# A vision tower: set-up order, denominators in four quadrants, column-wise tokens and ScalarE's order, changed together

### Which function is being tuned?

```
h = conv8x8(norm(concat(x, lu, ru, ld, rd)) * gamma + beta)     # 64 x 169 x 128
q' = exp(q proj); k' = exp(k proj); ctx = k'^T v                # 8 heads of 64
h = h + (q' ctx / (q' sum(k') + 1e-6)) Wout + bout              # on layernorm(h)
h = h + sum over top 2 of 8 experts: gate * W2(silu(W x) * V x) # on layernorm(h)
```

### Which lines change?

The diff cut to its core. The images' loads come first, on two queues (SyncE's and ScalarE's), and gamma and beta come through GpSimd's with all five planes side by side in 65 partitions; each constant has its own semaphore. The padding columns of `raw44` are gone: the normalisation of the shifted images is in two pieces, and the pads are written once per group. Tokens are numbered by patch columns, `(x y)` instead of `(y x)`, in `patches`, `bT`, the token ids and the output stores, which become eight for a pair instead of four. The denominators' sums go to four quadrants of 32 partitions with 86 columns each. Six scatters of a pair move from after the routing to the start of the next step. On ScalarE `image_sums` follows the keys' exponentials, and `image_squares` follows the copy to `xT`.

```diff
-PLACES = [(0, 0, 0, HEAD), (1, 0, TOK, HEAD), (2, 0, HEAD, TAIL), (2, 64, TOK + HEAD, TAIL)]
+COLS, ROWS = divmod(HEAD, NP1)
+PLACES = [run for i in range(2) for run in (
+    (i, 0, i, 0, COLS, 0, NP1), (i, COLS * NP1, i, COLS, 1, 0, ROWS),
+    (2, 64 * i, i, COLS, 1, ROWS, NP1 - ROWS), (2, 64 * i + NP1 - ROWS, i, COLS + 1, NP1 - COLS - 1, 0, NP1))]
+SUMS = 32
+PART = TOK // 2 + 2
+FIRST = [(0, 0), (TOK // 2, 2)]
...
-        mm = piece(16 * (D + HEADS)).rearrange("p (s i j n) -> p s i j n", s=2, i=2, j=4)
+        mm = piece(16 * (D + SUMS)).rearrange("p (s i j n) -> p s i j n", s=2, i=2, j=4)
...
         def _(sp):
+            sp.wait_ge(s("pads_zero"), 2)
+            load_inner(sp, 0, range(GI // 2, GI))
+            sp.dma_start(cst[:], const[:, 0:NKEPT]).then_inc(s("const_in"), 16)
+            sp.dma_start(wc_raw, convw.rearrange("e (g c) y x -> e g (c y x)", g=5)).then_inc(s("wc_in"), 16)
...
+            load_rows(sp, 0)
...
-                    for ch, row, first, rows in PLACES:
-                        sp.dma_start(out[bass.ds(m * PT + first, rows)], h2[row:row + rows, k % 2, ch]).then_inc(s(f"h2_out{k % 2}"), 16)
+                    image = out[bass.ds(m * PT, PT)].rearrange("(i y x) d -> i x y d", i=2, y=NP1)
+                    for ch, row, i, x0, nx, y0, ny in PLACES:
+                        sp.dma_start(image[i, x0:x0 + nx, y0:y0 + ny], h2[row:row + nx * ny, k % 2, ch]
+                                     ).then_inc(s(f"h2_out{k % 2}"), 16)
...
                 def broadcast(j):
                     for i in range(2):
-                        t = pe.matmul(bank[(7, 1)[j % 2]][:, (TOK + 1) * i:(TOK + 1) * (i + 1)], pick_head[:, i, j], rparts[:],
-                                      start=True, stop=True)
+                        for hf, (first, skip) in enumerate(FIRST):
+                            at = (TOK + 1) * i + first + skip
+                            t = pe.matmul(bank[(7, 1)[j % 2]][:, at:at + PART - skip], pick_head[:, i, j], rparts[0:104, hf, skip:],
+                                          start=True, stop=True)
...
                     for j in range(4):
-                        for i in range(2):
-                            t = pe.matmul(bank[7][32 * i:32 * i + HEADS, 0:TOK], mm[:, pc, i, j, D:],
-                                          qf[:, pc, j, TOK * i:TOK * i + TOK], start=(j == 0), stop=(j == 3))
+                        for hf, (first, _) in enumerate(FIRST):
+                            for i in range(2):
+                                quad, n_ = 32 * (2 * hf + i), PART - hf
+                                t = pe.matmul(bank[7][quad:quad + SUMS, 0:n_], mm[:, pc, i, j, D:],
+                                              qf[:, pc, j, TOK * i + first:TOK * i + first + n_], start=(j == 0), stop=(j == 3))
...
-                        dst = patches[:, par, q].rearrange("p b (y x) -> p x b y", y=NP1)
+                        dst = patches[:, par, q].rearrange("p b (x y) -> p x b y", y=NP1)
...
-                    ve.tensor_scalar(dsum[:], bank[7][0:40, 0:TOK], 1e-6, None, ALU.add).then_inc(s("dsum_ready"), 1)
+                    ve.tensor_scalar(dsum[:], bank[7][:, 0:PART], 1e-6, None, ALU.add).then_inc(s("dsum_ready"), 1)
...
-                    for r in (0, 32):
-                        t = ve.tensor_copy(rparts[r:r + HEADS, 0:TOK], rden[r:r + HEADS])
+                    for u in range(2):
+                        t = ve.tensor_copy(rparts[64 * u:64 * u + 64, u, 0:PART], rden[64 * u:64 * u + 64])
...
-                if fr and k == 0:
-                    image_sums(g + 1)
                 if b:
                     at_least(ac, s("g_done"), 2 * mb)
                     for ch in range(NCH):
...
                 if fr and k == 0:
-                    image_squares(g + 1)
+                    image_sums(g + 1)
                 if a:
                     ac.wait_ge(s("xt_done"), n + 1)
                     at_least(ac, s("k_mm"), NCH * (n - 1))
                     ac.copy(xT[:, pc, 0], bank[3][:, 0:NCH * 128]).then_inc(s("xT_high"), 1)
+                if fr and k == 0:
+                    image_squares(g + 1)
...
+            load_inner(ac, 0, range(GI // 2))
+            load_edges(ac, 0)
+            copy_edges(0)
+            image_squares(0, 0)
+            image_norm(0, 1)
+            image_norm(0, 0)
+            ac.wait_ge(s("beta_in"), 16 * 5)
...
+                if a and n > 3:
+                    wait_alone(po, setup_met, (s("sloti_ready"), md), (s("w1_ready"), md))
+                    scatter(range(NCH), 1 - pd)
+                late = n + 1 < NPAIR
...
-                if d:
+                if d and not late:
                     wait_alone(po, setup_met, (s("sloti_ready"), md + 1))
                     scatter((1, 2))
```

More of the change, by code:

```diff
@@ L300, in tokens, with load_rows @@
         TURN = {1: [None, None, 0, 1], 2: [None, None, 2, 3], 3: [4, 5, 6, None]}
-        NRAW = 3 * GI + 4
-        NSMALL = 11
-        setup_met = (s("small_in"), 16 * NSMALL)
+        NRAW, NRAW0 = GI + 2, GI
+        setup_met = (s("const_in"), 16)
+        def load_rows(eng, g):
+            for b in range(GI):
+                img = x[bass.ds(GI * g + b, 1)].rearrange("b c y x -> (b c) y x")
+                eng.dma_start(raw0[NP1 * b:NP1 * (b + 1)], img.rearrange("c (y k) x -> y c k x", k=PATCH)
+                              ).then_inc(s("raw0_in"), 16)
@@ new lines, in load_inner, with load_edges @@
+        def load_inner(eng, g, images_):
+            for b in images_:
+                img = x[bass.ds(GI * g + b, 1)].rearrange("b c y x -> (b c) y x")
+                eng.dma_start(raw44[NP2 * b + 1:NP2 * b + NP1], img[:, HALF:S - HALF].rearrange("c (y k) x -> y c k x", k=PATCH)
+                              ).then_inc(s("raw_in"), 16)
+        def load_edges(eng, g):
+            imgs = x[bass.ds(GI * g, GI)]
+            for p0, k0, y0 in ((0, HALF, 0), (NP1, 0, S - HALF)):
+                eng.dma_start(raw44[p0:R1:NP2, :, k0:k0 + HALF], imgs[:, :, y0:y0 + HALF]).then_inc(s("raw_in"), 16)
@@ L345, in _ @@
+            sp.dma_start(selr, const[:, NKEPT:]).then_inc(s("sel_in"), 16)
+            sp.dma_start(tokid[:], const[:, SEG["tok"][0]:SEG["tok"][1]]).then_inc(s("tok_in"), 16)
+            def load_group(g):
+                at_least(sp, s("norm_done"), 3 * g)
+                load_rows(sp, g)
+                load_inner(sp, g, range(GI))
+                load_edges(sp, g)
+            sp.wait_ge(s("const_in"), 16)
             pad = K("padrow").rearrange("p (a n) -> p a n", a=2)
@@ L404, in _ @@
[L404 to L441, removed]
@@ L451, in front_piece @@
             def front_piece(G, f, at_bank=0, ahead=0):
-                pe.wait_ge(s("norm_done"), 2 * G + 1 + max(1 - kind for kind, _, _ in PIECES[f]))
+                pe.wait_ge(s("norm_done"), 3 * G + 2 + max(1 - kind for kind, _, _ in PIECES[f]))
+                pe.wait_ge(s("pads_normal"), 2 * (G + 1))
                 at_least(pe, s("front_evac"), NPIECE * G + f - ahead)
@@ L462, in front_piece, with turn_maps @@
                 t.then_inc(s("front_t"), 1)
-            image_stats(0)
-            for f in range(NPIECE):
-                front_piece(0, f, f % 4, 3)
-                if f < 3:
-                    beta(f + 2)
-            pe.wait_ge(s("beta_copied"), 5)
+            def turn_maps(o_, t, half):
+                for px in range(*HALVES[half]):
+                    at = 5 * NP1 * (px - HALVES[half][0])
+                    q = pe.transpose(o_[:, at:at + 5 * NP1], patched[t][:, px], ident[0:5 * NP1, 0:5 * NP1])
+                return q
@@ new lines, in _ @@
+            pe.wait_ge(s("const_in"), 16)
+            pe.wait_ge(s("gamma_patched"), 1)
+            for half in range(2):
+                turn_maps(bank[5 + half], 0, half).then_inc(s("gamma_mm"), 1)
+            image_stats(0)
+            pe.wait_ge(s("wc_in"), 16)
+            for g in range(4):
+                mm_ = pe.transpose(bank[1][:, 128 * g:128 * g + 128], wc_raw[:, g], ident)
+            mm_.then_inc(s("wc_mm"), 1)
+            pe.transpose(bank[2][:, 0:128], wc_raw[:, 4], ident).then_inc(s("wc_mm"), 1)
@@ new lines, in _, with front @@
+            pe.wait_ge(s("pj_in"), 32)
+            pe.transpose(bank[4][:, 0:64], pj_raw.rearrange("p t d -> p (t d)"), ident[0:NF, 0:NF]).then_inc(s("pj_mm"), 1)
+            pe.wait_ge(s("wo_in"), 16)
+            for j in range(4):
+                mm_ = pe.transpose(bank[3][:, 128 * j:128 * j + 128], wo_raw[:, j], ident)
+            mm_.then_inc(s("wo_mm"), 1)
+            def front(f):
+                front_piece(0, f, (0, 7)[f % 2], 1)
+            front(0)
+            front(1)
+            pe.wait_ge(s("qkv_in"), 16)
@@ new lines, in _ @@
+            pe.wait_ge(s("pj_copied"), 2)
+            pe.wait_ge(s("gam_copied"), 2)
+            for t in range(2):
+                for j in range(4):
```

(131 more changed lines are left out.)

203 lines of the change are left out of this document (52 added, 151 removed).

### Where does the old version spend its time?

How to read it: one execution, slowest core, us unless ns; L and a number is a source line. 1 busy time by engine, 2 the same in 40 slices (tenths; PEclk the granted TensorE clock), 3 DMA queues, 4 the chain that set the end, 5 groups by cost and what they waited for, 6 DMA issues and landing times.

```text
span 1263.6 us, 29487 instructions
## 1 busy us (share of the span) xinstructions
PE 1134.4 (90%) x8352; PEld 954.4 (76%) x8353; DVE 890.2 (70%) x3191; ACT 573.9 (45%) x1317; POOL 601.4 (48%) x655
## 2 busy tenths in 40 slices
PE   4669999989999999999999962899999999999994
PEld 3647666767667667666677652899999999999994
DVE  5437778778777787787886667577777777777773
ACT  1453443534534434435333331555555555555552
POOL 0001443535443435344435445366666666666664
PEclk9589999999999999999999986899999999999998
DMA  8105121020020111210101004244444443443442
GB/s 153 45 19 169 32 58 40 28 71 31 28 73 24 54 42 37 61 37 23 36 21 38 26 30 134 44 56 53 55 53 56 52 56 53 55 54 51 58 52 26
DMA packets 87661, 65.77 MB, mean 52 GB/s; under 512 B 25915, under 2 KB 79995, under 8 KB 87583
## 3 DMA queue, kind: packets, MB, share of 16 engines
q0 software_dynamic: 32704, 24.99, 13.9%
q1 hardware_dynamic: 54878, 39.83, 12.7%
HBM read 33.07 MB, written 31.71 MB: 51 GB/s over the span
## 4 chain that ended last, share of the span: by engine, by line
PE 43%; DVE 4%; issue 3%; POOL 2%; DMA 1%; SPq 1%; ACT 0%; POOLq 0%; DVEq 0%; ACTq 0%
PE bank L1204 21%; PE bank L1216 13%; PE bank L563 2%; PE bank L1192 2%; PE bank L635 1%; DMA out_rows<-yo,dest 1%; POOL sorted_rows L1114 1%; PE bank L628 1%; PE bank L622 1%; PE bank L510 1%; DVE attn L788 1%; DVE patches L754 1%; DVE wl_all L1252 1%; DVE xtok L838 0%; POOL rstd L1095 0%
## 5 line engine op out<-in xcount | busy, mean ns | idle before, releaser
L1345 POOL DMA_INDIRECT out_rows<-yo,dest x184 | 301.7, 1640 | 168.5 <-issue 117.3
L1114 POOL DMA_INDIRECT sorted_rows<-xrow_all,sloti x192 | 192.1, 1000 | 233.2 <-DVE sloti L926 186.8
L1204 PE MATMUL bank<-xT_e,wv 128*128 128x256 f32 x2208 | 290.0, 287 | 0.9 <-DVE xT_e L1296 0.9
L1204 PEld LDWEIGHTS bank<-xT_e,wv 128*128 128x128 f32 x2208 | 273.0, 190 | 1.3 <-DVE xT_e L1296 1.3
L1303 DVE TENSOR_TENSOR hid<-sil,bank 128x256 f32<-128x256 f32 x368 | 155.2, 422 | 84.9 <-ACT sil L1274 65.6
L1274 ACT ACTIVATE sil<-bank 128x256 f32<-128x256 f32 x368 | 141.5, 385 | 161.5 <-PE bank L1204 138.9
L1216 PE MATMUL bank<-w,hid 128*128 x1472 | 179.5, 275 | 1.0 <-DVE hid L1303 1.0
L1216 PEld LDWEIGHTS bank<-w,hid 128*128 128x128 f32 x1472 | 171.5, 192 | 1.2 <-issue 1.2
L754 DVE TENSOR_TENSOR patches<-bank,gam 128x416 f32<-128x416 f32 (+3 forms) x160 | 103.8, 756 | 27.4 <-PE bank L460 24.3
L1031 ACT ACTIVATE attn<-bank 128x256 f32<-128x256 f32 x128 | 49.5, 386 | 152.1 <-PE bank L611 113.6
L1259 ACT CAST wv<-wv_all 128x1024 fp32r x92 | 96.3, 1047 | 40.5 <-issue 40.5
(11 more groups left out here) (183 smaller groups left out, 1944.4 us busy)
## 6 DMA issues: line engine op xcount, KB each, us to landing
xr<-sorted_rows SPq DMA_DIRECT2D x92, 130.0 KB
raw<-in_x SPq DMA_DIRECT2D x64, 84.5 KB
raw<-in_x SPq DMA_DIRECT2D x128, 39.0 KB
out_rows<-attn SPq DMA_DIRECT2D x64, 64.0 KB
sorted_rows<-xrow_all,sloti POOLq DMA_INDIRECT x192
out_rows<-yo,dest POOLq DMA_INDIRECT x184
wv_all<-in_L_ffn_W SPq DMA_DIRECT2D x8, 256.0 KB, 5.3
wv_all<-in_L_ffn_V SPq DMA_DIRECT2D x8, 256.0 KB, 5.4
```

The lines of the kernel that those rows point to most:

```text
L1114: po.indirect_dma_start(sorted_rows, bass.IndirectOffsetOnAxis(sloti[:, pd, j, ch:ch + 1], 0), xrow[:, pd, j, ch], None).then_inc(s(f"scat ...
L1204: q = pe.matmul(bank[fc][:, TT * m:TT * m + TT], wv[:, p, w_, m, cols], xT[:, p, x_], start=(w_ + x_ == 0), stop=(w_ == 1))
L1345: po.indirect_dma_start(out, bass.IndirectOffsetOnAxis(dest[:, p, a:a + 1], 0), yo[:, p, a], None, compute_op=ALU.add).then_inc(s(f"added{ ...
```

### How long did it take before?

| | us |
|---|---|
| median of 3 runs | 1256.59 (1253.66 to 1256.7) |
| the profiled execution, its own time | 1265.36 |
| its span in the trace | 1263.6 |
| TensorE busy | 1134.4 (90%) |
| VectorE busy | 890.2 (70%) |
| GpSimd busy | 601.4 |
| ScalarE busy | 573.9 |
| TensorE busy, 0 to 90 us | 51.1 |
| TensorE busy, 120 to 640 us | 488.7 |
| TensorE busy, 760 us to the end | 459.5 of 504 |

### What happened to the run time?

Run time went down by 3.2%.

The changed kernel took 1214.16 us (median of 4 runs, 1212.29 to 1218.56) against 1255.12 us before (4 runs): ratio 0.968, 95% interval 0.965 to 0.9705, so 41.0 us faster.

The account below looks back on a forecast made before the run. In the loop TensorE was taken as the limit, with only its waits to be won; set-up -23, second group's images -3, waits -18 and TensorE's price +10 gave -34 us, so 1223 us, range 1204 to 1244 us.

Parts of the forecast that it names:

- The set-up: Before the loop: first convolution starts near 36 us instead of 59.0, 23 us gained, plus about 3 for second group's images.
- 18 of waits: Loop, TensorE's waits for patches (17.4 us), h1T (6.0) and exponentials (4.1): 18 of these 27.5 us come back.
- 10 of price: Loop, TensorE: doubled records of sums and broadcasts cost 0.3 us in all a pair, 10 us for 32 pairs.
- the landing of the first images: Set-up: images issued first and on two queues land near 12 us instead of 34.2 us.
- The chain from there to the convolution: Set-up, from images' landing to first convolution: loses beta copies, takes in copies of constants, stays at 23 to 25 us.
- The 3 us for the second group: Set-up: second group's images, which ScalarE awaited until 67.8 us, come earlier, about 3 us gained.
- The reason given for the patches: Loop, copies into patches: written in contiguous runs, so TensorE's 17.4 us of waits for them shrink.
- The reason given for h1T: Loop: h1T stands behind the denominators on VectorE, which take half as many columns, so its 6.0 us wait shrinks.
- the reason given: Loop, ScalarE's order: the exponentials go first, so TensorE's 4.1 us of waits for them shrink.
- The sums: Loop, denominators on TensorE: 32 narrow records cost between 0.3 us less and 0.8 us more a pair.
- The broadcasts: Loop, denominators' broadcast on TensorE: sixteen records at 65 ns cost 0.4 us more a pair.
- The slow side: Doubled records keep 67 ns pitch (45 us), VectorE's waits stay, set-up gains only 12 us: about 1285 us; chance of slower 0.06.

Follow-up runs that it names:

- the whole numbering: Changed kernel with tokens numbered by patch rows again (patches, bias map, token ids and output stores as before the change): 1232.45 us, ratio 0.9809.
- the images alone on the DMA engines: Changed kernel with weights, unshifted images, the rest and beta issued only once the first group's shifted images have landed: 1213.29 us, ratio 0.9651.

### Why the prediction came close although its parts were off

Forecast were 1223 us and a range of 1204 to 1244; 1214.2 us was measured, 41 us gained where 34 were forecast. The main causes of the gain are two. With the new set-up alone, and the new handling of the images that belongs to it, the kernel took 1239.4 us, 17 us less than before. With only the stride of the copies into patches put back, the changed kernel took 1233.1 us, 19 us more than with contiguous writes. The other parts are small: the scatters put back cost 5.9 us, the two-quadrant denominators 3.1 us with overlapping intervals. The new order on ScalarE, and the later place of the images' sums on VectorE, were not run alone. The four worths (16.9, 18.3 for the whole numbering, 5.9 and 3.1 us) add up to 44.2 us, 3 more than the 41.0 of all together, so they are not quite independent.

That the total came so close is in part luck. The set-up was forecast at 26 us and measured at 17. The loop was forecast at 8 us, 18 of waits less 10 of price, and measured at 24. An error of 9 us one way and one of 16 the other left 7.

The loop by itself shows in the traces, from the start of the fifth convolution to that of the 29th. These are 24 steps or six groups of images, all at a granted clock of 1.00:

| kernel | us |
|---|---|
| before | 513.5 |
| the new set-up and image handling alone | 505.6 |
| changed, copies into patches strided | 495.7 |
| changed, scatters in their old place | 491.1 |
| changed, denominators in two quadrants | 484.9 |
| changed | 484.6 |

**The set-up, forecast at 23 us plus 3 for the second group; measured 17.** The images first on two queues did bring the first convolution forward: from 59.0 to 44.7 us with the new set-up alone, and to 42.8 with the rest of the change. Mis-sized was the landing of the first images, put near 12 us from no row and measured at 19.0. The chain from there to the convolution took 23.8 us, inside the 23 to 25 forecast. But the landing is not what holds the start: when weights, unshifted images and beta were held back until the shifted images had landed, these landed at 13.8 us and the convolution still started at 42.6 us. The step that failed treated the chain as one of fixed length behind one arrival. That it hangs on later arrivals, here the unshifted images at 26.7 us and the attention weights at 29.1, is read from the waits for them; no run moved those alone. The 3 us for the second group did not show: from the first to the fifth convolution 76.7 us passed before and 76.4 with the new set-up alone. So 14.3 of the 17 us show at the first convolution. The other 2.6 cannot be placed, as the profiled execution before was 8.8 us above its median.

**TensorE's waits in the loop, forecast at 18 of 27.5 us; measured more.** The waits for patches fell from 17.4 to 5.3 us, those for h1T (6.0) and for the exponentials (4.1) are gone: 22 us by the profile. The reason given for the patches held: copies of 416 elements fell from 896 to 585 ns, and writing by rows again put them back to 897 ns, alone. The reason given for h1T, the denominators on VectorE, did not hold. With the new set-up alone that wait was down to 0.9 us though the denominators were as before, and the changed kernel with two quadrants shows none. What freed it is not shown. The wait for the exponentials was still 3.0 us with the new set-up alone and is in none of the traces with ScalarE's new order, which agrees with the reason given, though that order was never run alone.

In the steady loop the wait for patches is the whole loss. When the strided copies took it from 4.9 back to 16.0 us, 11 us, those 24 steps grew by 11 us as well (484.6 to 495.7). The two profiled executions differ by 16.5 us. Of the rest, 4.2 us lie ahead of the fifth convolution: the first starts 1.4 us later, and between 70 and 80 us the granted clock was 0.83 instead of 1.00.

The Trainium skill, "SBUF — State Buffer", section "Door 1", says that consecutive accesses to one 16-byte line run at full bandwidth, and that each which crosses to a new line pays a penalty. This trace agrees in direction: with neighbours 52 bytes apart a copy took 897 ns, with neighbours 4 bytes apart 585.

**TensorE's price for the four quadrants, forecast at 10 us; not seen in the time.** The step was in two halves, and both were mis-sized, in opposite directions. The sums were to cost between 0.3 us less and 0.8 us more a pair. They cost 0.53 us less (1.25 to 0.72 us). The broadcasts were to cost 0.4 us more and cost 0.72 us more (0.90 to 1.62), because records of half the width start as far apart as whole ones. The net is 0.19 us a pair, 6 us for 32 pairs, not far from the forecast. What the forecast left out is that TensorE would have waited in that time. With two quadrants its attention products started about 0.6 us after the transposes before them, in three pairs of four, and waited for a multiplication on VectorE; with four they started after 0.33 us. With the denominators put back the kernel took 1217.3 us and the 24 steps 484.9 us against 484.6, so the four quadrants gained nothing that is clear of noise, and cost nothing.

The Trainium skill, "TensorEngine Tiling (Array Packing)", section "Tiling Modes", lists an array of 128 rows as four tiles of 32 columns that load weights and multiply in parallel. As an estimate by that rule, four quadrants would take the sums at up to twice the speed of two. The trace agrees in direction: 1.25 us became 0.72.

**The scatters were not in the forecast.** They were taken as a rearrangement off TensorE's path. Put back in their old place they cost 5.9 us, and the 24 steps grew by 6.5: six times the images' root on GpSimd came late behind them (11.1 us of waiting on VectorE), and TensorE then waited 4.8 us for VectorE's copies.

**The slow side** (1285 us) did not come: the doubled records of sums did not keep a pitch of 67 ns but started 18 ns apart, and the waits did not stay. Its terms, 45 us lost and 12 gained on 1256.6, add up to 1290 us, not 1285.

### What carries over to other kernels?

Where one engine is above 90% busy and its waits name a copy on another engine, look at the write pattern of that copy before its place in the program: an output order free to choose, chosen so that the copies write contiguously, was worth as much here as the whole new set-up (19 and 17 us). Splitting a product into narrow pieces paid here where the pieces went to different column groups of TensorE (1.25 to 0.72 us a pair), and cost where each piece still spanned all columns (0.90 to 1.62 us). What a shorter instruction is worth depends on who waits for it: VectorE's reciprocal fell from 1206 to 691 ns, and the time did not move. When loads are reordered, follow every arrival that the chain needs: bringing the first one 5 us forward moved the first convolution by 0.2 us here.

### What did the runs show of the hardware that was not expected?

Single-precision products with 32 columns of weights in four quadrants started about 18 ns apart: (0.80 - 0.24) / 31, with a mean record of 240 ns. Products with 8 columns of weights, in two quadrants and of twice the width, started 67 ns apart, and products of the same width over all 128 columns, x16 in 2.46 us, 144 ns apart. Taken for one quadrant, a record came every 72 ns for 86 columns, every 134 ns for 169, and over the whole array every 144 ns for 169: 0.84, 0.79 and 0.85 ns a column. So each quadrant went at about the pace of the whole array, and four of them ran side by side.

Broadcast records of 86 columns in the reduced-precision format started about as far apart as ones of 170: (0.54 - 0.28) / 3 = 87 ns against about 83 ns. Halving them halved nothing.

The granted clock moved a single convolution by 1.7 us. In the changed kernel the first convolution took 4.77 us, in the one with the images alone on the DMA engines 3.08 us. Windows of the two kernels (stretch, its length, then PE, PEld, DVE, ACT and POOL busy us with counts, granted clock, DMA share, GB/s), first the changed kernel:

```profile
36.00:42.00 6.00, 3.90 (x35) 3.49 (x33) 3.92 (x11) 1.96 (x4) 0.00 (x0) 1.00 0.65 105
42.00:46.00 4.00, 3.21 (x7) 2.01 (x8) 3.05 (x9) 2.27 (x6) 0.00 (x0) 0.65 0.00 0
```

```profile
36.00:42.00 6.00, 3.73 (x34) 3.34 (x32) 3.88 (x11) 3.57 (x7) 0.00 (x0) 1.00 0.29 62
42.00:46.00 4.00, 3.08 (x10) 1.82 (x10) 3.07 (x9) 0.65 (x4) 0.00 (x0) 1.00 0.00 0
```

TensorE had been busy for 3.90 and 3.73 of the 6 us before, nearly the same, yet the mean granted clock of the next four was 0.65 in one, a mix of the two levels (1.2 and 2.4 GHz), and 1.00 in the other. What brought the clock down is not shown. So a difference of 2 us between two set-ups is not by itself a sign of a better order.
